# Router weights folded through the attention product, a reordered first stage, and idle products on TensorE in the routing

**Profile.** The page is one execution under the profiler, slowest core; times in us unless marked ns, Lnnn a source line. Parts: engine busy times, 40 slices in busy tenths (PEclk is TensorE's granted clock), DMA queues, the critical chain, the costliest instruction groups (busy, mean ns, idle before and its releaser), DMA issues.

```text
span 364.2 us, 6452 instructions
## 1 busy us (share of the span) xinstructions
PE 276.7 (76%) x1866; PEld 245.7 (67%) x1867; DVE 171.0 (47%) x848; ACT 100.5 (28%) x379; POOL 55.5 (15%) x74
## 2 busy tenths in 40 slices
PE   5977376640006797762799999999999999999991
PEld 2756365530005575551599999999999999999980
DVE  3565588899999686627721211221211222212220
ACT  3356032226878514850021011011011011011100
POOL 3600000000000001210312112222112222111111
PEclk9789589995555999965799999999999999999997
DMA  7713789950000000014196878978886666786211
GB/s 204 212 34 86 108 219 335 419 225 0 2 0 1 3 0 0 3 36 144 29 288 220 245 232 293 299 223 305 292 253 195 184 203 219 246 257 183 76 14 16
DMA packets 35215, 57.39 MB, mean 158 GB/s; under 512 B 9477, under 2 KB 16485, under 8 KB 33809
## 3 DMA queue, kind: packets, MB, share of 16 engines
q10 hardware_dynamic: 19818, 32.33, 26.3%
q1 hardware_dynamic: 12304, 20.62, 17.5%
q0 software_dynamic: 3072, 4.20, 7.3%
HBM read 52.23 MB, written 4.91 MB: 157 GB/s over the span
## 4 chain that ended last, share of the span: by engine, by line
issue 36%; DVE 26%; PE 17%; POOL 7%; DMA 7%; ACT 5%; DVEq 0%; POOLq 0%; ACTq 0%; SPq 0%
POOL out L496 5%; DVE cost L826 5%; DVE reach L884 5%; DMA out<-big,target 4%; PE bank L1333 3%; PE bank L1233 3%; PE bank L1154 3%; DVE cost L821 2%; DVE below L866 2%; DVE reach L863 2%; PE bank L1194 2%; DVE shared L822 2%; POOL cost L478 2%; ACT xT L631 1%; ACT ctxn L623 1%
## 5 line engine op out<-in xcount | busy, mean ns | idle before, releaser
L1333 PE MATMUL bank<-big,weights 128*128 128x128 f32 x1024 | 119.7, 275 | 1.0 <-DVE big L1068 1.0
L1333 PEld LDWEIGHTS bank<-big,weights 128*128 128x128 f32 x1024 | 118.0, 192 | 2.2 <-DVE big L1068 1.2
L1077 DVE TENSOR_TENSOR big<-cost,bank 128x512 f32<-128x512 f32 x32 | 22.0, 687 | 111.1 <-PE bank L1333 75.0
L1345 PE MATMUL bank<-weights,big 128*128 x256 | 61.2, 382 | 0.3 <-issue 0.2
L669 ACT ACTIVATE cost<-bank 128x512 f32<-128x512 f32 x32 | 19.1, 597 | 147.4 <-PE bank L1333 147.4
L1345 PEld LDWEIGHTS bank<-weights,big 128*128 128x128 f32 x256 | 46.1, 190 | 5.9 <-issue 0.9
L1194 PE MATMUL bank<-attn_w,ident 128*128 128x256 f32 x58 | 16.7, 451 | 33.7 <-DVE reach L884 33.7
L1194 PEld LDWEIGHTS bank<-attn_w,ident 128*128 128x128 f32 x58 | 13.2, 233 | 36.2 <-issue 33.9
L478 POOL DMA_INDIRECT cost<-normed_rows,fetch x16 | 16.4, 1022 | 121.7 <-PE bank L1320 103.4
L496 POOL DMA_INDIRECT out<-big,target x16 | 25.3, 1584 | 36.6 <-DVE big L1084 32.9
L471 POOL TENSOR_TENSOR xs<-xs,ctxn 100x512 f32<-100x512 f32 x4 | 5.1, 1272 | 138.9 <-DVE ctxn L957 138.9
(11 more groups left out here) (220 smaller groups left out, 351.8 us busy)
## 6 DMA issues: line engine op xcount, KB each, us to landing
weights<-gate_proj ACTq DMA_DIRECT2D x30, 512.0 KB, 5.8
weights<-up_proj ACTq DMA_DIRECT2D x30, 512.0 KB, 7.1
weights<-down_proj SPq DMA_DIRECT2D x8, 1024.0 KB, 15.8
ctxn<-ctx_n SPq DMA_DIRECT2D x2, 1024.0 KB, 6.3
shared<-ctx_t SPq DMA_DIRECT2D x4, 300.0 KB, 5.7
shared<-ctx_t SPq DMA_DIRECT2D x2, 600.0 KB, 8.9
weights<-gate_proj SPq DMA_DIRECT2D x2, 512.0 KB, 12.0
weights<-up_proj SPq DMA_DIRECT2D x2, 512.0 KB, 12.7
```

The source lines that it names most:

```text
L1077: nc.vector.tensor_tensor(hidT[:, q, :, :], act_g[:, q, :].rearrange("p (f j) -> p f j", f=4), bank[2 + q][:, :].rearrange("p (f j) -> p f ...
L1333: last = nc.tensor.matmul(bank[2 * k + q][:, f * ST:(f + 1) * ST], gate_up_w[:, p, k, c, o:o + 128], tT[:, p, c, :], start=(c == 0), stop= ...
L1345: last = nc.tensor.matmul(bank[6][:, 0:H], hidT[:, q, f, :], down_w[:, bass.ds(at + o, H)], start=(q == 0 and f == 0), stop=(q == 1 and f ...
```

**Starting point.**

| what | before |
|---|---|
| median of three runs | 365.64 us |
| the profiled execution's own time, and its span | 365.95 us, 364.2 us |
| TensorE busy | 276.7 us (76%) |
| VectorE busy | 171.0 us (47%) |
| ScalarE busy | 100.5 us (28%) |
| GpSimd busy | 55.5 us (15%) |
| chain that ended last | issue 36%, DVE 26%, PE 17%, POOL 7%, DMA 7%, ACT 5% |
| L1194, idle products in fp32 (x58 in two passes each) | 16.7 us |

**Computes.**

```python
def _layernorm(x, eps=1e-05):
    return (x - mean(x)) / sqrt(var(x) + eps)

x = x + vmap(_align_one)(ctx_1024, _layernorm(x))
y = _layernorm(x)
# the expert layer on y
h = y + layer_norm(y, ln1_g, ln1_b) @ attn_w.T
t = layer_norm(h, ln2_g, ln2_b)            # x_hat * g + b
logits = t @ gate_w.T                      # 8 experts
top_vals, top_idx = top_k(logits, 2)
rw = softmax(top_vals)
out = sum over e of comb[:, e] * (silu(t @ gate_proj[e].T) * (t @ up_proj[e].T)) @ down_proj[e].T
x = x + (h + out)
```

**Modification.** The first stage loads the context pair by pair (PAIRS) instead of in three loads, the last half of x ahead of pairs 1 to 3, and the second quarter of x later on ScalarE's queue; norms, squares and copies are called in another order, and 17 idle products stand at the start instead of 12. While the cost recurrence runs, TensorE and ScalarE multiply ln1's gain and the centring of a norm into the attention weights (`folded`), and do the same for the router's weights, taken directly and through the attention product. The middle part then turns only x + expanded, makes one product of 272 columns (256 of attention, twice 8 of router scores), and applies means and deviations to its results. h is kept in `xn`; router scores and the top-8 searches follow pair by pair. Idle products are added before and after the expansion's products and at five places up to the first expert tile; eight before the middle part are gone.

```diff
-IDLE = 12
+IDLE = 17
...
+        PAIRS = [(2 * g, 2) for g in range(PG)]
...
             load_x(sp, 0)
             load_ctx(sp, 0)
-            load_ctx(sp, 1)
             load_x(sp, 2)
-            load_ctx(sp, 2)
+            for g in range(1, PG):
+                load_ctx(sp, g)
...
+            def add_shift(g):
+                pool.wait_ge(s_y, g + 1)
+                pool.wait_ge(s_fold, 4)
+                pool.tensor_tensor(xn[0:J, 2 * g:2 * g + 2, :], xn[0:J, 2 * g:2 * g + 2, :],
+                                   shift_row[0:J, :].unsqueeze(1).to_broadcast([J, 2, H]), ALU.add).then_inc(s_yc, 1)
+
+            def add_h(g):
                 pool.wait_ge(s_h, g + 1)
                 pool.tensor_tensor(xs[0:J, 2 * g:2 * g + 2, :], xs[0:J, 2 * g:2 * g + 2, :],
-                                   hs[0:J, 2 * g:2 * g + 2, :], ALU.add).then_inc(s_sum, 1)
+                                   xn[0:J, 2 * g:2 * g + 2, :], ALU.add).then_inc(s_sum, 1)
+
+            add_shift(0)
+            add_shift(1)
+            add_shift(2)
+            add_h(0)
+            add_shift(3)
+            add_h(1)
+            add_h(2)
+            add_h(3)
...
+            act.wait_ge(s_pool, POOL_FIRST)
             load_x(act, 1)
...
             squares(0)
             copy_turned_x(1)
-            squares(1)
             first_deviation(2)
             first_deviation(3)
+            squares(1)
+            copy_turned_x(2)
             distances(0, 2)
-            copy_turned_x(2)
             squares(2)
             copy_turned_x(3)
+            distances(2, 2)
             squares(3)
-            distances(2, 2)
             distances(4, 2)
...
+            def prepare_gains():
+                act.wait_ge(s_small, 48)
+                for c in range(HC):
+                    nc.scalar.activation(gained[:, c, :], attn_w[:, c, :], ACT.Identity, scale=ln_w[:, 0, c:c + 1])
+                    nc.scalar.activation(gained_gate[:, c, :], gate_w[:, c, :], ACT.Identity, scale=ln_w[:, 2, c:c + 1])
+                    for n in range(2):
+                        last = nc.scalar.activation(bias_wide[:, n, c, :], unit[:, 0:J], ACT.Identity,
+                                                    scale=ln_w[:, 2 * n + 1, c:c + 1])
+                last.then_inc(s_fold, 1)
+
+            def copy_centred():
+                act.wait_ge(s_folded, 1)
+                nc.scalar.activation(folded[:, :, 0:H], bank[4][:, :].rearrange("p (c o) -> p c o", c=HC), ACT.Copy)
+                nc.scalar.activation(folded[:, :, H:H + NE], bank[5][:, 0:HC * NE].rearrange("p (c e) -> p c e", c=HC), ACT.Copy)
+                nc.scalar.activation(by_output[:, :, :], bank[2][:, :].rearrange("p (c h) -> p c h", c=HC), ACT.Copy)
+                nc.scalar.activation(shift_row[0:J, :], bank[6][0:J, 0:H], ACT.Copy)
+                nc.scalar.activation(gate_row[0:J, 1, :], bank[5][0:J, 16:16 + NE], ACT.Copy).then_inc(s_fold, 1)
+
+            def copy_through():
+                act.wait_ge(s_folded, 2)
+                at = bank[5][:, 32:32 + HC * NE].rearrange("p (c e) -> p c e", c=HC)
+                nc.scalar.activation(through[:, :, :], at, ACT.Copy)
+                for c in range(HC):
+                    last = nc.scalar.activation(gained_through[:, c, :], at[:, c, :], ACT.Identity, scale=ln_w[:, 0, c:c + 1])
+                last.then_inc(s_fold, 1)
+
+            def copy_gates():
+                act.wait_ge(s_folded, 3)
+                nc.scalar.activation(folded[:, :, H + NE:FW], bank[5][:, 48:48 + HC * NE].rearrange("p (c e) -> p c e", c=HC),
+                                     ACT.Copy)
+                nc.scalar.activation(gate_row[0:J, 0, :], bank[5][0:J, 24:24 + NE], ACT.Copy).then_inc(s_fold, 1)
+
             act.wait_ge(s_pool, POOL_ALL)
             for g in range(W // GC):
+                if g == 8:
+                    prepare_gains()
+                if g == 11:
+                    copy_centred()
+                if g == 13:
+                    copy_through()
+                if g == 15:
+                    copy_gates()
...
+            def deviation(g):
+                act.wait_ge(s_mv, g + 1)
+                nc.scalar.activation(std[0:J, 0, 2 * g:2 * g + 2], mv[0:J, 0, 2 * g:2 * g + 2, 1],
+                                     ACT.Sqrt, bias=eps[0:J, 0:1])
+                nc.scalar.activation(std[0:J, 1, 2 * g:2 * g + 2], mv[0:J, 0, 2 * g:2 * g + 2, 1],
+                                     ACT.Sqrt, bias=eps[0:J, 1:2], scale=1.0 + EPS).then_inc(s_dev, 1)
+
+            def copy_turned(g):
+                act.wait_ge(s_xt, g + 1)
+                nc.scalar.activation(xT[:, :, 2 * g:2 * g + 2, :],
+                                     bank[g % 2][:, 0:HC * 2 * J].rearrange("p (c b j) -> p c b j", c=HC, b=2),
+                                     ACT.Copy).then_inc(s_xtc, 1)
+
+            def second_norm(g):
+                act.wait_ge(s_scale, g + 1)
                 for b in (2 * g, 2 * g + 1):
...
+                    last = nc.scalar.activation(xn[0:J, b, :], xs[0:J, b, :], ACT.Identity,
+                                                scale=rstd[0:J, 0, b:b + 1], bias=shift[0:J, 0, b:b + 1])
+                last.then_inc(s_y, 1)
+
+            def h_deviation(g):
+                act.wait_ge(s_hv, g + 1)
+                nc.scalar.activation(std[0:J, 2, 2 * g:2 * g + 2], mv[0:J, 2, 2 * g:2 * g + 2, 1],
+                                     ACT.Sqrt, bias=eps[0:J, 0:1]).then_inc(s_hdev, 1)
+
+            def third_norm(g):
+                act.wait_ge(s_hscale, g + 1)
+                for b in (2 * g, 2 * g + 1):
+                    last = nc.scalar.activation(zs[0:J, b, :], xn[0:J, b, :], ACT.Identity,
+                                                scale=rstd[0:J, 2, b:b + 1], bias=shift[0:J, 2, b:b + 1])
+                last.then_inc(s_t, 1)
+
+            deviation(0)
+            copy_turned(0)
+            deviation(1)
+            second_norm(0)
+            second_norm(1)
+            deviation(2)
+            copy_turned(1)
+            second_norm(2)
+            h_deviation(0)
+            deviation(3)
+            copy_turned(2)
+            copy_turned(3)
+            second_norm(3)
+            h_deviation(1)
+            act.wait_ge(s_exp, PG)
+            third_norm(0)
+            third_norm(1)
+            h_deviation(2)
+            third_norm(2)
+            h_deviation(3)
+            third_norm(3)
...
+            moments(3)
             first_norm(2)
+            first_norm(3)
+            norms_by_row(0)
+            norms_by_column(4)
+            square_out(0)
             add_halves(1)
-            norms_by_row(0)
-            square_out(0)
             square_out(1)
-            moments(3)
-            first_norm(3)
-            norms_by_column(4)
             square_out(2)
             square_out(3)
             add_halves(2)
+            norms_by_row(4)
+            square_out(4)
+            square_out(5)
             add_halves(3)
-            norms_by_row(4)
-            for b in range(4, NB):
-                square_out(b)
+            square_out(6)
+            square_out(7)
...
+            def attn_of(b):
+                return bank[4 + b // 2 if b % 2 == 0 else 2 + b // 2 % 2][0:J, 0:FW]
+
+            def expanded(g):
+                dve.wait_ge(s_exp, g + 1)
+                nc.vector.tensor_tensor(two(xs, g), two(xs, g), pair(4 + g), ALU.add).then_inc(s_x2, 1)
+                dve.wait_ge(s_x2, g + 1)
+                for b in (2 * g, 2 * g + 1):
+                    last = nc.vector.bn_stats(out=bn6[0:J, 0, b, :], in_=xs[0:J, b, :])
+                link(last)
+                for b in (2 * g, 2 * g + 1):
+                    last = nc.vector.bn_aggr(out=mv[0:J, 0, b, :], in_=bn6[0:J, 0, b, :])
+                last.then_inc(s_mv, 1)
+
+            def scales(g):
+                o = slice(2 * g, 2 * g + 2)
+                dve.wait_ge(s_mv, g + 1)
+                dve.wait_ge(s_dev, g + 1)
+                link(nc.vector.reciprocal(rstd[0:J, 0:2, o], std[0:J, 0:2, o]))
+                nc.vector.scalar_tensor_tensor(shift[0:J, 0, o], mv[0:J, 0, o, 0], -1.0, rstd[0:J, 0, o],
+                                               ALU.mult, ALU.mult).then_inc(s_scale, 1)
+
+            def hidden_state(g):
+                both = (2 * g, 2 * g + 1)
+                dve.wait_ge(s_att, g + 1)
+                dve.wait_ge(s_yc, g + 1)
+                for b in both:
+                    last = nc.vector.scalar_tensor_tensor(xn[0:J, b, :], attn_of(b)[:, 0:H], rstd[0:J, 1, b:b + 1], xn[0:J, b, :],
+                                                          ALU.mult, ALU.add)
+                last.then_inc(s_h, 1)
+                for b in both:
+                    last = nc.vector.scalar_tensor_tensor(logit[0:J, 0, b, :], attn_of(b)[:, H:H + NE], rstd[0:J, 0, b:b + 1],
+                                                          gate_row[0:J, 0, :], ALU.mult, ALU.add)
```

(224 more changed lines are left out.)

108 lines of the change are left out of this document (19 added, 89 removed).

**Estimate beforehand.** The prediction took chains handing work between TensorE, ScalarE and VectorE as the bound, not one engine. First stage 4 us plus middle part 11 us made 15 us saved, so 350.5 us, range 346 to 355.5.

**Outcome.** The kernel now needs 3.5% less time.

The changed kernel takes 352.62 us (median of four runs, 351.87 to 356.09) against 366.27 us for the one before on the same chip: the ratio is 0.9648, with a 95% interval of 0.9571 to 0.9725, so it is faster by 13.65 us. The profiled execution took 353.34 us. Medians here hold every run; the ratios leave out executions more than 1.5% above the fastest of their kernel.

A forecast was written before the change was run, and what follows sets the result against it.

The forecast's parts named there:

- 11 us on this part: Middle part, last residual add to end of top-8 search: one turn and one product, search ending at 155 against 166.6 us.
- 22.8 us of work and about 4 of waits: Middle part: VectorE sets the pace, an estimated 5.7 us for each of four pairs plus some 4 us of waits.
- The folding costs nothing: Cost recurrence: the folding sits where TensorE and ScalarE have idle time, so it adds no time.
- The first stage gives 4 us: First stage: more idle products, earlier x loads and norms, and smaller context loads take back about 4 us.
- The seventeen idle products: Start of the first stage: they should end just before the first norm, since twelve took 4.12 us.
- The routing is even: Routing: idle products gain perhaps 0.5 us, and the sigmoid's table load costs about as much.
- The sigmoid's table load: Routing: ScalarE's load, hidden before, costs about as much as the perhaps 0.5 us that idle products gain.
- The 0.5 us that the idle products were to gain: Routing: VectorE's small steps are the chain at the lower clock (0.50); idle products gain perhaps 0.5 us there.
- Less clock in the expert tiles: Expert tiles: added products bring the clock to 0.9, 172 us grow by 19, time 370 us; chance of slower 0.02.

**Why the prediction was right, and which of its steps were off.**

**The main cause.** The forecast was 350.5 us (346 to 355.5) and the time is 352.62. The kernel is faster because the middle part, from the first residual add to the top values of the router, fell from 38.35 us to 25.99: gains and centring are folded into the weights, so that one turn and one product remain for each pair. It was shown both ways. With everything but the folded middle part the kernel took 364.71 us against 366.31 for the one before (ratio 0.9958); with the folded middle part alone the ratio was 0.9703, 10.9 us, with an interval of 8.1 to 13.7. The forecast had put 11 us on this part against the 12.4 of the traces, and its reason holds: it gave VectorE 22.8 us of work and about 4 of waits, and the trace has 21.9 and 4.1, where VectorE stood idle for 15.3 us before. The folding, the order by pairs and the missing idle products came together and were not all tried apart. Without the eight idle products that stood ahead of the first turn, and with nothing else changed, the old middle part took 35.97 us, so 2.4 us are theirs. The top-8 searches now follow pair by pair: those that wait for the last scores take 1.87 us up to the subtraction in the kernel before (eight batches) and 0.56 in the one after (two), an estimated 1.3 us. The rest, an estimated 8.7, is left for the turns and products that are gone.

**The folding costs nothing: wrong.** The prediction said so since TensorE and ScalarE have idle time in the cost recurrence. They have it as a share, but not at its end. The three steps are handed back and forth between the two engines in the order of the program, so the choices of the recurrence that stand behind them come late, and VectorE waits for them before it can walk back. The recurrence took 37.75 us before, 38.65 with the folding where the clock stayed full (two executions) and 39.93 where it fell to 0.69 on the way; in the slowest execution of the kernel with the folded middle part alone (360.75 us) the clock was 0.50 there and the recurrence took 43.19. With the folding three groups of steps earlier it took 37.73 us, and the kernel 350.32 us.

**The first stage gives 4 us: too much, and not by the clock that it named.** It gave 2.76 us in the two profiles, and 2.4 by the means of three executions with the new stage and four with the old one. The forecast read from the profile before that the first products run at the lower clock, 1.34 us for a pair, and meant to win this back with more idle products. The pair takes 0.76 us in the changed kernel, but it took 0.76 in three other executions with the old stage and twelve idle products too, so the 1.34 was that of one execution in four. TensorE's longest wait behind its first turns did get shorter: 2.47 to 3.01 us in the four traces with the old stage, 1.77 and 1.78 us for the squares of the last pair in the three with the new one. In the changed kernel's profile the clock fell to 0.50 behind it and the last pairs of products took 1.3 us each instead of 0.72; in two other executions of the same stage it stayed full, and the recurrence began at 36.29 and 35.98 us instead of 37.95. What each part of the new stage gives was not tried apart. By the times alone (355.51 us with the old first stage, 352.62 with the new) the intervals overlap. The seventeen idle products were to end just ahead of the first norm. They took 6.77 us, more than the 5.8 that twelve in 4.12 us would make, and the first turn began at 7.87, 0.81 us after the norm (7.06), where it had followed 0.14 us after it.

**The routing is even: off by half a microsecond.** The sigmoid's table load comes into the open and costs 0.49 us between the top values and the count, as the forecast said. The Trainium skill's "ScalarE: Activation LUTs", section "What ACT_TABLE_LOAD costs", gives 1283 ns for the load and about 1380 ns of drain with it. The trace agrees on the load (1.28 us); of a drain nothing is seen, as the load starts at 153.91, 0.02 us after the norm ahead of it ends, and the sigmoid 0.01 us after it. The 0.5 us that the idle products were to gain in VectorE's chain did not come: from the count to the row indices it was 7.21 us with them and 7.26 without, and 7.27 before. The first tile began 6.13 us after the indices with them and 7.19 without, but the kernel before had 6.03 in its profile.

**Less clock in the expert tiles: did not come.** The strongest way to a slower kernel was a clock of 0.9 there. It was 1.00 from 240 to 300 us, as before, and the tiles took 182.09 us against 182.26 (the forecast had them at 172).

So the range held the time, but partly by luck: the 1.4 us that the middle part gave beyond its 11 made up for part of the 1.2 us that the first stage lacked, the 2.2 us of the folding and the half microsecond of the routing.

**What to carry to other kernels.**

Work put beside a long recurrence has to end some steps before it: idle time as a share of a stage says nothing of the last results that the next stage waits for. Shorten a chain by taking whole handovers between engines out of it, and count what stands in the open once it is shorter, such as a table load. An idle product is free only where it ends before the real work is ready. When the chain beside it gets shorter or longer, the idle products have to be counted anew, and at the lower clock: fourteen took 5.80 us there, twelve took 2.75 us at the full clock. Read the clock of one stage in more than one execution before a change is built on it.

**What was not expected.**

- The same fourteen idle products behind the middle part are free with the new one and cost 2.3 us with the old one, where they ran at the lower clock for 5.80 us and held the count of choices.
- The clock differs between executions of the same code. From the spans to the first residual add it was 7.06 us in the kernel before and 9.03 with only a later part changed. The Trainium skill's "TensorE: Matmul & The Clock Gate", section "HAM oscillation — how this bites in real kernels", tells of a kernel whose waits for DMA brought the clock down again and again. The trace of the changed kernel agrees at 28 to 31 us in so far as the clock is 0.50 behind a wait of 1.78 us, there for VectorE. But two other executions with the same first stage, behind waits of 1.77 and 1.78 us, kept 1.00.
- The runs of the changed kernel spread over 4.2 us (351.87 to 356.09), those with the folding earlier over 1.9 us (349.58 to 351.51). That the second is steadier because TensorE's clock matters less to it at the end of the recurrence fits the traces (with the folding late, VectorE's wait there was 0.81, 2.09 or 5.39 us; with it early there was none), but was not tried by itself.
